# New instruction orders for all four compute engines in a one-launch transformer kernel, with 66 instead of 91 keep-warm transposes

### What does this kernel compute?

```python
def reference(x, ctx, g_xattn, g_ffn, ...):          # x, ctx: (32, 64, 128)
    x = x + tanh(g_xattn[0]) * attn(ln(x), ctx, ctx)  # 16 heads of 64, 128 memory slots
    x = x + tanh(g_ffn[0])   * sign_ffn(ln(x))        # 128 -> 512 -> 512 -> 128, weights of +-1
    x = x + tanh(g_xattn[1]) * recurrent(ln(x), ctx, ctx)
    x = x + tanh(g_ffn[1])   * moe(ln(x))             # 32 experts of width 64, 8 chosen, and a shared one
    return x

def step(carry, xs):                                  # recurrent: 64 steps in sequence
    r, state = carry
    qt, kt, vt = xs
    r = decay * r + kt * vt
    inp = (qt * r).reshape(B, D) @ Wi.T + bi
    gate = sigmoid(inp @ Wg.T + bg)
    blended = gate * state + (1.0 - gate) * inp
    state = tanh(blended @ A.T + inp @ Bm.T)
    return (r, state), state @ Wo.T + bo

def body(acc, expert):                                # moe: all experts, weighted by w (0 where not chosen)
    wg, wu, wd, w = expert
    h = silu(flat @ wg.T) * (flat @ wu.T)
    return acc + w[:, None] * (h @ wd.T), None
```

### Which lines change?

Only the four lists of words change; no stage, tile, semaphore or transfer does. TensorE's list begins with 26 instead of 20 identity transposes, and holds 66 instead of 91 behind that. The expert work of part 0 now ends before the last recurrence step (`dn:8,0` before `st:63`; before, `dn:3,0` to `dn:8,0` stood behind it), and two transposes of part 1 do as well. Behind `st:63`, products of the same array form stand more often side by side. Early in the lists value and key projections, scores and outputs are regrouped, GpSimd and VectorE take up their first jobs in another order, and the routing of VectorE (`rt`) is spread otherwise between its other jobs.

```diff
--- before.py
+++ after.py
@@ -72,51 +72,50 @@
 
 
 PE_ORDER = """
-warm:0,20 kp:0 kp:1 kp:2 tr0 kp:3 vp:0 qp:0 vp:1 sc:0 qp:1 vp:2 sc:1 qp:2 vp:3 qp:3 sc:2 kp:4 tp:0 qp:4 sc:3 ou:0 kp:5 tp:1 qp:5 sc:4 vp:4 tp:2 kp:6
-sc:5 qp:6 ou:1 tp:3 kp:7 sc:6 ou:2 vp:5 tp:4 qp:7 ou:3 vp:6 sc:7 ou:4 tp:5 vp:7 sc:8 tp:6 pj:0 ou:5 pj:1 tp:7 pj:2 ou:6 pj:3 pj:4 ou:7 pj:5 pj:6 pj:7
-sc:9 sc:10 T0:0 tp:8 L1:0,0 L1:1,0 L1:2,0 L2:0,0 L1:3,0 L2:1,0 L2:2,0 L2:3,0 L2:4,0 L2:5,0 L2:6,0 L2:7,0 L3:0,0 L3:1,0 sc:11 ou:8 sc:12 tp:9 T1:0 Wi:0
-sc:13 Bm:0 Wg:0 tp:10 ou:9 pj:8 tp:11 Zd:0 ou:10 st:1 pj:9 tp:12 st:2 sc:14 pj:10 st:3 sc:15 st:4 ou:11 tp:13 st:5 ou:12 pj:11 st:6 tp:14 st:7 ou:13
-st:8 tp:15 ou:14 st:9 pj:12 pj:13 st:10 pj:14 ou:15 st:11 warm:1,3 pj:15 st:12 warm:1,7 st:13 warm:1,2 T0:1 warm:1,1 st:14 warm:1,1 L1:0,1 warm:1,1
-L1:1,1 st:15 L1:2,1 warm:1,1 L2:0,1 st:16 L1:3,1 L2:1,1 st:17 L2:2,1 warm:1,1 st:18 L2:3,1 warm:1,1 L2:4,1 st:19 L2:5,1 warm:1,1 st:20 L2:6,1 warm:1,1
-st:21 L2:7,1 L3:0,1 st:22 L3:1,1 warm:1,1 st:23 warm:1,5 st:24 warm:1,5 st:25 warm:1,5 st:26 warm:1,2 T1:1 warm:1,1 st:27 warm:1,1 Wi:1 warm:1,2 st:28
-warm:1,1 Bm:1 warm:1,1 st:29 Wg:1 warm:1,3 st:30 warm:1,2 Zd:1 warm:1,1 st:31 warm:1,5 st:32 ro:0 warm:1,3 st:33 warm:1,5 st:34 warm:1,3 T2:0 st:35
-warm:1,2 lg:0 warm:1,1 st:36 G:0,0 warm:1,1 st:37 U:0,0 warm:1,1 st:38 G:1,0 warm:1,1 st:39 U:1,0 warm:1,1 st:40 warm:1,1 G:2,0 st:41 U:2,0 warm:1,1
-st:42 Th:0,0 warm:1,3 st:43 warm:1,1 G:3,0 st:44 U:3,0 warm:1,1 st:45 G:4,0 warm:1,1 st:46 U:4,0 warm:1,1 st:47 warm:1,1 G:5,0 st:48 ro:1 Th:1,0 st:49
-U:5,0 warm:1,1 st:50 G:6,0 warm:1,1 st:51 U:6,0 T2:1 st:52 warm:1,1 G:7,0 st:53 Th:2,0 lg:1 warm:1,1 st:54 U:7,0 warm:1,1 st:55 Th:3,0 G:8,0 warm:1,1
-st:56 Th:4,0 dn:0,0 st:57 G:0,1 st:58 U:0,1 st:59 G:1,1 Th:5,0 st:60 U:1,1 Th:6,0 st:61 dn:1,0 G:2,1 st:62 dn:2,0 U:2,1 st:63 G:3,1 ro:2 Th:7,0 dn:3,0
-U:3,1 dn:4,0 Th:8,0 T2:2 dn:5,0 Th:0,1 dn:6,0 G:4,1 dn:7,0 G:0,2 lg:2 dn:8,0 U:0,2 Th:1,1 dn:0,1 G:1,2 dn:1,1 Th:2,1 U:1,2 Th:3,1 G:2,2 dn:2,1 U:2,2
-dn:3,1 Th:4,1 G:3,2 dn:4,1 U:3,2 Th:0,2 warm:1,1 Th:1,2 G:4,2 dn:0,2 Th:2,2 dn:1,2 Th:3,2 dn:2,2 Th:4,2 dn:3,2 warm:1,1 dn:4,2
+warm:0,26 kp:0 kp:1 kp:2 tr0 vp:0 qp:0 kp:3 vp:1 qp:1 sc:0 qp:2 vp:2 sc:1 qp:3 vp:3 sc:2 kp:4 vp:4 tp:0 qp:4 sc:3 ou:0 kp:5 vp:5 tp:1 qp:5 sc:4 ou:1
+tp:2 kp:6 vp:6 qp:6 sc:5 ou:2 sc:6 tp:3 kp:7 vp:7 qp:7 tp:4 ou:3 sc:7 pj:0 tp:5 pj:1 sc:8 ou:4 pj:2 tp:6 pj:3 ou:5 pj:4 tp:7 ou:6 pj:5 ou:7 pj:6 pj:7
+sc:9 sc:10 T0:0 tp:8 L1:0,0 L1:1,0 L1:2,0 L2:0,0 L1:3,0 L2:1,0 L2:2,0 tp:9 L2:3,0 L2:4,0 L2:5,0 L2:6,0 L3:0,0 L2:7,0 sc:11 L3:1,0 sc:12 ou:8 tp:10
+sc:13 ou:9 T1:0 sc:14 Wi:0 tp:11 Bm:0 Wg:0 ou:10 pj:8 Zd:0 tp:12 pj:9 st:1 ou:11 st:2 sc:15 st:3 tp:13 pj:10 st:4 ou:12 st:5 tp:14 pj:11 st:6 ou:13
+st:7 ou:14 st:8 tp:15 pj:12 st:9 pj:13 pj:14 st:10 ou:15 st:11 warm:1,1 pj:15 warm:1,1 st:12 warm:1,5 st:13 warm:1,2 T0:1 warm:1,1 st:14 L1:0,1
+warm:1,1 st:15 L1:1,1 warm:1,1 L1:2,1 st:16 L2:0,1 L1:3,1 st:17 L2:1,1 warm:1,1 st:18 L2:2,1 warm:1,1 L2:3,1 st:19 L2:4,1 warm:1,1 st:20 L2:5,1
+warm:1,1 st:21 L2:6,1 warm:1,1 st:22 L2:7,1 L3:0,1 st:23 L3:1,1 warm:1,1 st:24 warm:1,5 st:25 warm:1,5 st:26 warm:1,5 T1:1 st:27 warm:1,2 Wi:1 st:28
+warm:1,2 Bm:1 st:29 Wg:1 warm:1,3 st:30 warm:1,2 Zd:1 warm:1,1 st:31 warm:1,3 ro:0 st:32 warm:1,5 st:33 warm:1,5 st:34 T2:0 warm:1,3 st:35 G:0,0 lg:0
+st:36 U:0,0 warm:1,1 st:37 G:1,0 warm:1,1 st:38 U:1,0 warm:1,1 st:39 warm:1,1 G:2,0 st:40 U:2,0 warm:1,1 st:41 warm:1,1 G:3,0 st:42 Th:0,0 U:3,0 st:43
+Th:1,0 G:4,0 st:44 U:4,0 dn:0,0 st:45 G:5,0 Th:2,0 st:46 U:5,0 Th:3,0 st:47 G:6,0 Th:4,0 st:48 U:6,0 ro:1 st:49 G:7,0 dn:1,0 st:50 U:7,0 dn:2,0 T2:1
+st:51 dn:3,0 G:8,0 st:52 dn:4,0 Th:5,0 st:53 G:0,1 lg:1 st:54 U:0,1 st:55 Th:6,0 dn:5,0 st:56 Th:7,0 dn:6,0 st:57 Th:8,0 G:1,1 st:58 U:1,1 st:59 G:2,1
+st:60 dn:7,0 Th:0,1 st:61 U:2,1 st:62 Th:1,1 dn:8,0 st:63 G:3,1 ro:2 U:3,1 G:4,1 dn:0,1 Th:2,1 T2:2 dn:1,1 G:0,2 Th:3,1 lg:2 U:0,2 G:1,2 dn:2,1 U:1,2
+Th:4,1 G:2,2 dn:3,1 U:2,2 dn:4,1 G:3,2 Th:0,2 U:3,2 Th:1,2 warm:1,1 Th:2,2 dn:0,2 G:4,2 dn:1,2 Th:3,2 dn:2,2 Th:4,2 dn:3,2 dn:4,2
 """
 DVE_ORDER = """
...
-la:2,1 le:2,1 gd:24 ln:2,1 gd:25 lm:2,1 xn:2,1 gd:26 ret:1 gd:27 gd:28 gd:29 dr:1 gd:30 gd:31 gd:32 res2:0 ls:3,0 gd:33 la:3,0 le:3,0 xc:3,0 gd:34
-xf:0 ln:3,0 gd:35 lm:3,0 rs:0,0 rs:1,0 rs:2,0 gd:36 rt:0,0 rt:1,0 gd:37 rt:2,0 rt:3,0 rt:4,0 gd:38 up:0,0 rt:5,0 rt:6,0 gd:39 uq:0,0 rt:7,0 gd:40
-rt:8,0 rt:9,0 rt:10,0 rt:11,0 gd:41 up:1,0 rt:12,0 gd:42 uq:1,0 up:2,0 gd:43 uq:2,0 gd:44 gd:45 up:3,0 gd:46 uq:3,0 gd:47 up:4,0 gd:48 uq:4,0 res2:1
-gd:49 ls:3,1 la:3,1 le:3,1 gd:50 up:5,0 xc:3,1 ln:3,1 gd:51 uq:5,0 xf:1 lm:3,1 gd:52 rs:0,1 rs:1,1 rs:2,1 gd:53 up:6,0 rt:0,1 gd:54 uq:6,0 rt:1,1
-gd:55 up:7,0 rt:2,1 uq:7,0 gd:56 up:8,0 rt:3,1 uq:8,0 rt:4,1 gd:57 rt:5,1 rt:6,1 rt:7,1 gd:58 rt:8,1 rt:9,1 rt:10,1 rt:11,1 gd:59 rt:12,1 up:0,1 gd:60
-uq:0,1 gd:61 up:1,1 uq:1,1 gd:62 res2:2 ls:3,2 la:3,2 xc:3,2 le:3,2 up:2,1 xf:2 uq:2,1 up:3,1 ln:3,2 uq:3,1 lm:3,2 rs:0,2 rs:1,2 rs:2,2 up:4,1 uq:4,1
-res3:0 rt:0,2 rt:1,2 rt:2,2 up:0,2 rt:3,2 uq:0,2 rt:4,2 rt:5,2 rt:6,2 rt:7,2 rt:8,2 rt:9,2 rt:10,2 rt:11,2 rt:12,2 up:1,2 uq:1,2 up:2,2 uq:2,2 res3:1
-up:3,2 uq:3,2 up:4,2 uq:4,2 res3:2
...
+rc:11 xn:2,0 pc:10 ret:0 rc:12 mx:13 mx:14 pc:11 dr:0 gd:0 rc:13 gd:1 pc:12 gd:2 rc:14 mx:15 gd:3 pc:13 gd:4 rc:15 gd:5 pc:14 gd:6 gd:7 gd:8 pc:15
+gd:9 gd:10 gd:11 res0:1 ls:1,1 gd:12 la:1,1 xc:1,1 gd:13 gd:14 gd:15 gd:16 le:1,1 gd:17 gd:18 gd:19 gd:20 ln:1,1 lm:1,1 gd:21 gd:22 fsx:1 gd:23 res1:1
+ls:2,1 gd:24 la:2,1 le:2,1 gd:25 ln:2,1 lm:2,1 xn:2,1 gd:26 ret:1 gd:27 gd:28 gd:29 dr:1 gd:30 gd:31 res2:0 gd:32 ls:3,0 la:3,0 gd:33 xc:3,0 le:3,0
+gd:34 xf:0 ln:3,0 lm:3,0 rs:0,0 gd:35 rs:1,0 gd:36 rt:0,0 rt:1,0 rt:2,0 gd:37 rt:3,0 up:0,0 rt:4,0 gd:38 uq:0,0 rt:5,0 rt:6,0 gd:39 rt:7,0 up:1,0
+rt:8,0 gd:40 uq:1,0 gd:41 up:2,0 gd:42 uq:2,0 gd:43 up:3,0 gd:44 uq:3,0 up:4,0 gd:45 uq:4,0 gd:46 gd:47 rt:9,0 up:5,0 gd:48 uq:5,0 res2:1 ls:3,1 gd:49
+la:3,1 up:6,0 xc:3,1 gd:50 uq:6,0 le:3,1 up:7,0 rt:10,0 gd:51 xf:1 uq:7,0 gd:52 ln:3,1 lm:3,1 gd:53 up:8,0 rt:11,0 rs:2,0 rt:12,0 rs:0,1 gd:54 uq:8,0
+rs:1,1 rt:0,1 gd:55 rt:1,1 rt:2,1 gd:56 rt:3,1 up:0,1 rt:4,1 gd:57 rt:5,1 uq:0,1 rt:6,1 gd:58 rt:7,1 rt:8,1 gd:59 up:1,1 gd:60 uq:1,1 gd:61 gd:62
+up:2,1 res3:0 uq:2,1 res2:2 ls:3,2 rt:9,1 la:3,2 xc:3,2 up:3,1 le:3,2 uq:3,1 xf:2 rs:2,1 ln:3,2 rt:10,1 rt:11,1 up:4,1 lm:3,2 rs:0,2 rt:12,1 rs:1,2
+uq:4,1 rt:0,2 rs:2,2 rt:1,2 rt:2,2 rt:3,2 up:0,2 rt:4,2 uq:0,2 rt:5,2 rt:6,2 rt:7,2 up:1,2 rt:8,2 uq:1,2 rt:9,2 up:2,2 uq:2,2 rt:10,2 rt:11,2 res3:1
+up:3,2 uq:3,2 up:4,2 uq:4,2 rt:12,2 res3:2
 """
 ACT_ORDER = """
...
 """
 POOL_ORDER = """
-pow0 sta:0 sta:1 sta:2 nm:0,0 nm:0,1 nm:1,0 nm:1,1 nm:2,0 nm:2,1 nm:3,0 nm:3,1 nm:4,0 nm:4,1 bo0:0 bo0:1 nm:5,0 nm:5,1 fk:0 nm:6,0 nm:6,1 bo1 nm:7,0
-nm:7,1 fk:1 fk:2 nm:8,0 nm:8,1 lp:1,0 nm:9,0 nm:9,1 nm:10,0 nm:10,1 lp:2,0 xb1:0 nm:11,0 nm:11,1 nm:12,0 nm:12,1 nm:13,0 nm:13,1 nm:14,0 nm:14,1
-nm:15,0 nm:15,1 lp:1,1 lp:2,1 xb1:1 lp:3,0 wt:0,0 wt:1,0 wt:2,0 wt:3,0 wt:4,0 lp:3,1 wt:5,0 wt:6,0 wt:7,0 wt:0,1 wt:1,1 lp:3,2 wt:2,1 wt:3,1 wt:0,2
+pow0 sta:0 nm:0,0 nm:0,1 nm:1,0 nm:1,1 nm:2,0 nm:2,1 sta:1 nm:3,0 sta:2 nm:3,1 nm:4,0 nm:4,1 fk:0 nm:5,0 nm:5,1 nm:6,0 nm:6,1 bo0:0 nm:7,0 nm:7,1
+bo0:1 nm:8,0 fk:1 nm:8,1 fk:2 lp:1,0 nm:9,0 nm:9,1 nm:10,0 nm:10,1 lp:2,0 nm:11,0 nm:11,1 nm:12,0 nm:12,1 nm:13,0 nm:13,1 bo1 nm:14,0 xb1:0 nm:14,1
+nm:15,0 nm:15,1 lp:1,1 lp:2,1 lp:3,0 xb1:1 wt:0,0 wt:1,0 wt:2,0 wt:3,0 wt:4,0 wt:5,0 lp:3,1 wt:6,0 wt:7,0 wt:0,1 wt:1,1 wt:2,1 lp:3,2 wt:3,1 wt:0,2
 wt:1,2 wt:2,2 wt:3,2
 """
```

More of the change, by code:

```diff
@@ L89 @@
+st:51 dn:3,0 G:8,0 st:52 dn:4,0 Th:5,0 st:53 G:0,1 lg:1 st:54 U:0,1 st:55 Th:6,0 dn:5,0 st:56 Th:7,0 dn:6,0 st:57 Th:8,0 G:1,1 st:58 U:1,1 st:59 G:2,1
+st:60 dn:7,0 Th:0,1 st:61 U:2,1 st:62 Th:1,1 dn:8,0 st:63 G:3,1 ro:2 U:3,1 G:4,1 dn:0,1 Th:2,1 T2:2 dn:1,1 G:0,2 Th:3,1 lg:2 U:0,2 G:1,2 dn:2,1 U:1,2
+Th:4,1 G:2,2 dn:3,1 U:2,2 dn:4,1 G:3,2 Th:0,2 U:3,2 Th:1,2 warm:1,1 Th:2,2 dn:0,2 G:4,2 dn:1,2 Th:3,2 dn:2,2 Th:4,2 dn:3,2 dn:4,2
 """
 DVE_ORDER = """
-mask ls:0,0 la:0,0 le:0,0 fsc:0 fsc:1 ln:0,0 fsc:2 lm:0,0 fsc:3 xn:0,0 fsc:4 qcols fsd:0 fsd:1 fsd:2 vev:0 scan vev:1 mx:0 vev:2 mx:1 rc:0 vev:3 mx:2
@@ L92 @@
[L92 to L95, removed]
@@ L100 @@
-gd:55 up:7,0 rt:2,1 uq:7,0 gd:56 up:8,0 rt:3,1 uq:8,0 rt:4,1 gd:57 rt:5,1 rt:6,1 rt:7,1 gd:58 rt:8,1 rt:9,1 rt:10,1 rt:11,1 gd:59 rt:12,1 up:0,1 gd:60
-uq:0,1 gd:61 up:1,1 uq:1,1 gd:62 res2:2 ls:3,2 la:3,2 xc:3,2 le:3,2 up:2,1 xf:2 uq:2,1 up:3,1 ln:3,2 uq:3,1 lm:3,2 rs:0,2 rs:1,2 rs:2,2 up:4,1 uq:4,1
-res3:0 rt:0,2 rt:1,2 rt:2,2 up:0,2 rt:3,2 uq:0,2 rt:4,2 rt:5,2 rt:6,2 rt:7,2 rt:8,2 rt:9,2 rt:10,2 rt:11,2 rt:12,2 up:1,2 uq:1,2 up:2,2 uq:2,2 res3:1
-up:3,2 uq:3,2 up:4,2 uq:4,2 res3:2
+mask ls:0,0 la:0,0 le:0,0 ln:0,0 fsc:0 lm:0,0 xn:0,0 fsc:1 qcols vev:0 vev:1 mx:0 fsc:2 vev:2 rc:0 vev:3 mx:1 pc:0 rc:1 mx:2 vev:4 fsc:3 mx:3 rc:2
@@ new lines @@
```

(19 more changed lines are left out.)

### What did one profiled run look like?

The page is one execution under the profiler, slowest core; times in us unless marked ns, Lnnn a source line. Parts: engine busy times, 40 slices in busy tenths (PEclk is TensorE's granted clock), DMA queues, the critical chain, the costliest instruction groups (busy, mean ns, idle before and its releaser), DMA issues.

```text
span 136.4 us, 4124 instructions; the slowest of 8 cores (134.0 to 136.4 us)
## 1 busy us (share of the span) xinstructions
PE 127.2 (93%) x1477; PEld 100.8 (74%) x1477; DVE 76.2 (56%) x308; ACT 62.9 (46%) x224; POOL 42.3 (31%) x74
## 2 busy tenths in 40 slices
PE   4969879999989988999999999999999999999992
PEld 4837557678877966888889988888777766856661
DVE  3276464766637068575251163477568863768532
ACT  4044766787926425764332424234354544424350
POOL 2050333786963414363010020101333312221310
PEclk9999999999999999999999999999999999999999
DMA  2998960722502429420000001000000000000000
GB/s 50 213 336 268 252 195 9 109 42 60 180 5 82 148 53 169 170 82 0 5 0 2 5 2 38 0 0 5 0 0 0 5 2 0 0 0 24 0 10 12
DMA packets 5043, 8.64 MB, mean 63 GB/s; under 512 B 736, under 2 KB 1824, under 8 KB 5024
## 3 DMA queue, kind: packets, MB, share of 16 engines
q1 hardware_dynamic: 4880, 7.98, 22.5%
q10 hardware_dynamic: 144, 0.41, 1.0%
HBM read 8.12 MB, written 0.13 MB: 61 GB/s over the span
## 4 chain that ended last, share of the span: by engine, by line
PE 82%; DVE 4%; issue 4%; DMA 4%; ACT 2%; POOL 2%; DVEq 0%; POOLq 0%; ACTq 0%
PE bank L947 10%; PE bank L784 8%; PE score L975 7%; PE score L972 6%; PE bank L1038 6%; PE bank L849 5%; PE bank L865 4%; PE score L837 4%; PE bank L880 4%; PE score L1011 4%; PE bank L914 4%; DMA x_tok<-in_x 4%; PE bank L808 3%; PE bank L870 3%; PE bank L817 3%
## 5 line engine op out<-in xcount | busy, mean ns | idle before, releaser
L370 POOL TENSOR_TENSOR prob<-prob,inv_sum 128x256 f32<-128x256 f32 x32 | 19.0, 615 | 22.4 <-DVE inv_sum L585 22.4
L784 PE MATMUL bank<-ident 128*128 128x128 f32 x111 | 23.3, 306 | 1.8 <-POOL ident L422 1.8
L947 PEld LDWEIGHTS bank<-gated,half_a 128*128 128x128 f32 x126 | 18.8, 188 | 7.1 <-DVE gated L682 4.9
L484 ACT ACTIVATE state<-bank 128x4 f32<-128x4 f32 x64 | 11.0, 172 | 24.5 <-PE bank L947 24.1
L947 PE MATMUL bank<-gated,half_a 128*128 128x4 f32 x126 | 22.0, 245 | 0.0
L682 DVE SCALAR_TENSOR_TENSOR gated<-bank,state 128x4 f32<-128x4 f32 x63 | 10.1, 161 | 20.3 <-ACT state L484 18.9
L784 PEld LDWEIGHTS bank<-ident 128*128 128x128 f32 x111 | 16.9, 172 | 2.2 <-issue 1.9
L416 POOL TENSOR_TENSOR hid<-gu,chosen 128x256 f32<-128x256 f32 x16 | 9.9, 617 | 27.6 <-DVE gu L751 16.9
L447 ACT ACTIVATE prob<-score,row_min 128x256 f32<-128x256 f32 x32 | 15.0, 473 | 2.5 <-PE bank L849 2.4
L365 POOL TENSOR_TENSOR rstd<-mean_var,minus_half 128x1 f32<-128x1 f32 (+1 forms) x8 | 4.6, 572 | 35.8 <-DVE mean_var L548 35.8
L590 DVE COPY pt<-bank 128x512 f32<-128x512 f32 x16 | 11.0, 690 | 5.2 <-PE bank L849 4.8
(11 more groups left out here) (136 smaller groups left out, 222.2 us busy)
## 6 DMA issues: line engine op xcount, KB each, us to landing
expert<-in_gate_w SPq DMA_DIRECT2D x4, 256.0 KB, 3.9
expert<-in_up_w SPq DMA_DIRECT2D x4, 256.0 KB, 4.4
expert<-in_down_w SPq DMA_DIRECT2D x4, 256.0 KB, 3.5
q_mk<-in_q_mk SPq DMA_DIRECT2D x2, 256.0 KB, 6.7
v_w<-in_v SPq DMA_DIRECT2D x2, 256.0 KB, 7.6
mv<-in_mv SPq DMA_DIRECT2D x2, 256.0 KB, 6.9
q_mk<-in_q_mk SPq DMA_DIRECT2D x1, 512.0 KB, 9.1
v_w<-in_v SPq DMA_DIRECT2D x1, 512.0 KB, 9.6
```

What stands on the lines that cost most here:

```text
L370: nc.gpsimd.tensor_tensor(pb, pb, inv_sum[:, i % 2, e:e + 1].to_broadcast([P, KW]), ALU.mult).wait_op(s_inv, i + 1, GE).then_inc(s_pn, 1)
L484: nc.scalar.activation(of_step(state[:, h, :], t), of_step(B_Z[h][:, 0:TH], t), ACT.Tanh).wait_op(s_z, t + 1, GE).then_inc(s_st, 1)
L784: nc.tensor.transpose(B_WARM[part][:, 0:P], ident[:], ident[:])
L947: nc.tensor.matmul(of_step(B_Z[t // SH][:, 0:TH], t), half_a[:, 0, :], gated[:, (t - 1) % 2, :], start=False, stop=True, skip_group_check= ...
```

### How long did it take before?

| | |
|---|---|
| time, median of 3 runs | 138.03 us (137.92 to 138.53) |
| the profiled execution | 137.94 us, span 136.4 us on the slowest core (134.0 to 136.4) |
| TensorE matmuls busy | 127.2 us (93%) |
| VectorE / ScalarE / GpSimd busy | 76.2 / 62.9 / 42.3 us |
| TensorE in the chain that ended last | 82% of the span |
| granted TensorE clock | 1.00 in nearly every stretch (0.95 in the last) |
| identity transposes (line 784) | 111 in all (20 before the first product, 91 later), 23.3 us |
| recurrence step, matmul (line 947) | 63, 22.0 us |

### What happened to the run time?

The edit saved 3.0% of the run time.

The new kernel took 133.99 us (median of 4 runs, 133.37 to 137.94) beside 138.28 us for the kernel before (4 runs, 137.92 to 140.21); the ratio is 0.970 (95% interval 0.966 to 0.974), so the change made the kernel 4.2 us faster.

What follows compares the result with a forecast made beforehand. TensorE was taken to bound the kernel, with the recurrence paced by its loop or the work between steps. 138.0 - 3.6 + 1.1 - 0.3 = 135.2, plus 0.3 us for VectorE: 135.5 us, range 133.6 to 137.9.

Steps and rivals of the forecast that it cites:

- The main cause: Behind step 63, TensorE and the last part's routing share the chain; less TensorE work takes 3.6 us off the 19.0 us tail.
- work moved ahead of step 63: Six down products at 0.45 us, four transposes at about 0.25 us and a keep-warm transpose leave the tail: some 3.5 us.
- changes of array form: Behind step 63, 18 instead of 32; at 0.09 to 0.17 us each, 14 fewer are worth 1.3 to 2.4 us.
- The two latencies: In the tail: last part's logits to its routing's end, 4.2 us; last up product to the end, 4.2 us whatever the order.
- The term that was mis-sized: Steps 35 to 63: moved work raises 26.2 to 27.3 us, 1.1 us back; steps with it take 0.92 to 1.3 us.
- The keep-warm transposes: Steps 35 to 63: the 25 that go stood mostly where the recurrence's own loop set the pace.
- Ahead of step 35: Nearly nothing expected: three fewer form changes in the attention, step 1 later by what later steps then lack; minus 0.3 us.
- The strongest way to the other side: VectorE's dense jobs delay gates by some 0.2 us, steps 44 to 63; last part's chain takes back the rest: 139 us; slower 0.09.
- a further 0.3 us for VectorE: VectorE jobs that delay recurrence steps add 0.3 us to the summed 135.2 us.

### Why was the prediction right, and where a term was off?

**The main cause.** The prediction said that TensorE bounds the stretch behind step 63, the last recurrence step, and that the change makes this stretch shorter by more than it puts back ahead of it. That held. TensorE was nearly the whole chain there, and the change takes work and changes of array form (how many rows and columns of the array a product uses) out of it: the stretch from step 63 to the last down product shrank from 18.57 to 14.79 us, 3.78 of the 4.2 us that the kernel gained. With the new orders from step 35 on alone, on otherwise old lists, the kernel took 0.977 of the time before (0.972 to 0.982), 3.2 us less, and that stretch was the same 14.79 us.

**Two things shorten it, and each was priced by itself.** One is work moved ahead of step 63. With four of the six moved down products put right behind step 63 again, the stretch grew by 1.86 us (16.65 instead of 14.79), all of it ahead of the first gate product; at the places that the old order had for them, further back, their cost was not measured. The other is changes of array form. With eight transposes put in so that they made 16 more changes, the stretch was 1.66 us longer than with the same eight put beside words of their own form: 0.104 us for a change, so by estimate some 1.5 us for the 14 that the new order saves. The prediction had bounded a change at 0.09 to 0.17 us; the value lies at the low end, and at 0.125 us where TensorE has no slack. The Trainium skill, TensorEngine Tiling (Array Packing), section Tiling Modes (Key Properties), says that changing the tiling mode, and not just the tile, drains TensorE; by that rule grouping words of one form pays, and the runs agree: 0.17 us or more of idle weight load at a change, and 0.104 us net.

**The sum of the two is more than the gain, as forecast.** Six down products at some 0.47 us (the four measured took 1.86 us with one more change of form), four transposes (0.9 us together), a keep-warm transpose (0.11 us) and 14 changes (1.5 us) make an estimate of 5.3 us. The prediction's own terms made 4.8 to 5.9 us, and it took only 3.6 us, because the last part waits for its own routing; 3.78 us came. What it took off for these waits was a judgement and not a sum, so that it came out within 0.2 us is partly luck. The two latencies that it named are nearly as it had them: from the logits of the last 64 tokens to GpSimd's first multiplication by their routing weights 4.15 us before and 3.97 us now (118.21 to 122.18 us), and from the first word behind the last up product to the last down product 4.4 us before and 3.97 us now (124.41 to 128.38 us); it had called the second one 4.2 us whatever the order. The chain of waits now runs partly over VectorE's norm and routing there, and TensorE stands idle for 0.8 us of the stretch where it had no gap before, 0.27 and 0.34 us of it ahead of two gate products. The other 0.7 us of the difference between 5.3 and 3.78 us was not located; the 5.3 us is itself an estimate.

**The term that was mis-sized: what the moved work costs in the recurrence.** The prediction added up steps 35 to 63 word by word and got 1.1 us more; it was 0.34 us (+0.58 up to step 48, -0.24 behind it), 0.56 us with the old lists ahead of it. It had put steps with a down product or two transposes at 0.92 to 1.3 us. Those with a pair of transposes beside a gate or up product took 0.85 to 0.92 us, and of those with a down product only the ones that hold a full gate or up product too took more than 1.0 us (steps 45, 50 and 51: 1.12, 1.20 and 1.21 us). It had also taken 0.85 us for the shortest step, where the old order has steps of 0.77 to 0.81 us (38, 45 and 58). And the old order had four long steps at the end, 60 to 63, of 1.17, 1.07, 1.35 and 1.44 us, where 128*64 products stood among transposes and down products; the new one has 0.90, 0.99, 0.80 and 1.00 us there. These 1.3 us pay for most of what steps 36, 45, 49, 50 and 51 cost more (1.5 us together). Taking the four down products out of steps 55 to 63 again gave back only 0.21 us.

**The keep-warm transposes** are transposes of the identity whose result nobody reads. The prediction said that the 25 that go stood mostly where the recurrence's own loop sets the pace, and told this of steps 35 to 63. Of the 25, 18 stood behind step 35; the other 7 stood ahead of it, and 7 are left behind it. That those behind step 35 were free is right: with all 25 of the old order's transposes behind step 35 taken out of the old kernel, steps 35 to 63 took 26.2 us as before, ratio 1.000 (0.997 to 1.003) where the clock held. But a cost was overlooked: in 4 of 11 executions of that kernel the clock fell on one or two cores and it took 148.5 to 150.6 us. The moved down products seem to stand in for them: in the new kernel with four of them put back behind step 63, the clock fell in all five executions (139.4 to 141.5 us), in the profiled one behind step 57 or 58, where they had been.

**Ahead of step 35** the prediction said 0.3 us less. The stretches of the new kernel say 0.6 us less (steps 1 to 11 1.24 us shorter, the others 0.6 us longer together); with the new orders up to step 34 alone the kernel took 0.998 of the time before (0.995 to 1.001), at most 0.55% less. Between these the size stays open, and it is small either way.

**The strongest way to the other side** was that VectorE's dense jobs would hold up each step between 44 and 63. Steps 45, 49, 50 and 51 did become 0.2 to 0.3 us longer (1.12, 1.12, 1.20 and 1.21 us), but these hold TensorE's own moved words (down products, and head outputs of the recurrence in step 49); the other steps there took 0.80 to 1.04 us, and the last part's chain took back 1.5 us of an estimated 5.3, not all. VectorE did hold up one step, outside that stretch: step 36 took 1.15 us instead of 0.85, because its gate product starts 0.36 us behind the end of VectorE's copy of its input. With the new orders from step 35 on alone the trace names this wait (0.34 us) and the step took 1.37 us. The predicted 135.5 us was 1.5 us too high: the recurrence was charged 1.1 us and a further 0.3 us for VectorE where 0.34 us came in all, the stretches ahead of step 35 gave 0.3 us more than it had taken, and the tail 0.2 us more. All these errors go the same way, and the measured 133.99 us lies 0.4 us inside the low end of the range.

### What carries over to other kernels?

Find the stretch where one engine is the whole chain of waits, and move work out of it into a stretch that a dependent loop paces; there it costs a fraction of its length (here 0.2 us between the steps for what cost 1.86 us behind them). Then order what is left so that products of one array form stand together: a change costs some 0.1 us of TensorE, as much as a small transpose. Work in gaps that seem idle may be holding the clock, and so may work that was moved there: before taking it out, time enough executions to see the rare slow ones.
